# Block 1's strips asked for during the set-up, and VectorE's first turns reordered round the tables

### What is the reference?

```python
def reference(x, L0_conv_weights, L0_conv_bias):
    # for each of the 15 partitions of {row in, col in, row out, col out}:
    #   Y += einsum(...)  e.g. X itself, X transposed, row sums, column sums,
    #   the diagonal, the total; spread over rows, columns, all, or the diagonal
    #   ... mixed over channels by weights[i], divided by N per summed axis
    #   return Y + sum(bias)
    x = x + _L0_conv_ref(_gn(x), L0_conv_weights, L0_conv_bias)
    return x
```

### What does the change do?

On SyncE, block 1's strips are issued behind block 0's first rows as soon as the ring's tiles have been read, without waiting for the tables: channels 8 to 15 in full, channels 0 to 7 without their first three of eight column groups (where `vec`, `full` and `middle` lie). ScalarE issues those three groups in block 0 after unit 2, once all four splits are done; half 1 thus counts eight DMAs more. On VectorE turn 0 moves ahead of the wait for the summed variance, and turns 2 and 3 move behind the tables and the release of the set-up; turn 1 stays ahead of them.

```diff
--- before.py
+++ after.py
@@ -51,6 +51,8 @@
 LEAD = 4
 STRIPS_NEXT = {5: range(0, 4), 6: range(4, 8), 7: range(8, 12)}
 STRIPS_LATE = range(12, 16)
+CLEAR_B = 3
+SPLIT_STRIPS = C8 * 16
 PIECE_DMAS = Q * 16
 PIECE_STORES = C * 16
 ALL_DIRECT = BLOCKS * PIECES // 2 * PIECE_STORES
@@ -257,9 +259,9 @@
             eng.dma_start(piece_side(mixed_flat, LOWER, kk, rr),
                           direct_dram(x, at_block, kk, rr)).then_inc(direct_loaded[kk % 2], 16)
 
-        def load_strips(eng, at_block, par, cs):
+        def load_strips(eng, at_block, par, cs, bs=slice(0, SB)):
             for c in cs:
-                eng.dma_start(channel_side(UPPER, par, c), channel_dram(x, at_block, c)).then_inc(turned_loaded[par], 16)
+                eng.dma_start(channel_side(UPPER, par, c)[:, bs], channel_dram(x, at_block, c)[:, bs]).then_inc(turned_loaded[par], 16)
 
         block = ctx.enter_context(nc.Block())
 
@@ -300,9 +302,10 @@
             for kk in range(2):
                 for rr in range(Q):
                     load_rows(sp, first, kk, rr)
-            sp.wait_ge(tables_summed, 1)
-            sp.wait_ge(along_ready, 4)
-            load_strips(sp, block_of(1, False), 1, range(C))
+            sp.wait_ge(rows_read, TILES1)
+            sp.wait_ge(cols_read, TILES1)
+            load_strips(sp, block_of(1, False), 1, range(C8, C))
+            load_strips(sp, block_of(1, False), 1, range(C8), slice(CLEAR_B, SB))
 
             def block_rows(p, diag=False, next_diag=False, last=False):
                 here = place(sp, p, diag)
@@ -456,6 +459,9 @@
                         one = nc.scalar.activation(result[:, lo:lo + B], banks[:, m, :], ACT.Identity,
                                                    bias=per_row_now[:, par, k * M_UNIT + m:k * M_UNIT + m + 1])
                     one.then_inc(evacuated, 1)
+                    if k == 2 and first:
+                        act.wait_ge(along_ready, 4)
+                        load_strips(act, following, 1 - par, range(C8), slice(0, CLEAR_B))
                     if k == 0 and not first and left > 1:
                         load_strips(act, following, 1 - par, STRIPS_LATE)
                     elif k >= min(STRIPS_NEXT) and left > 2:
@@ -628,7 +634,7 @@
             def turn(p, par, k, piece_freed=True):
 
                 if k == 0:
-                    dve.wait_ge(turned_loaded[par], p * (STRIP_DMAS // 2) + (STRIP_DMAS // 2 * (2 - par)))
+                    dve.wait_ge(turned_loaded[par], p * (STRIP_DMAS // 2) + (STRIP_DMAS // 2 * (2 - par) + par * SPLIT_STRIPS))
                 if k % 2 == 0 and piece_freed:
                     dve.wait_ge(mixed, p * UNITS + k - 2)
                 v.transpose(unit_side(mixed_flat, UPPER, k), unit_strips(UPPER, par, k)).then_inc(turned_ready, 1)
@@ -647,6 +653,7 @@
                                  g_mean.unsqueeze(2).to_broadcast([P, GROUPS, PER_GROUP]), ALU.subtract))
             link(v.tensor_tensor(centred, centred, centred, ALU.mult))
             v.tensor_tensor(centred, centred, row_stats[:, 1, :], ALU.add).then_inc(spread_ready, 1)
+            turn(0, 0, 0, piece_freed=False)
             dve.wait_ge(var_summed, 1)
             link(v.tensor_reduce(g_var, psum[:, 6, 0:TILES1].rearrange("p (k t) -> p k t", t=PER_GROUP), AX_X, ALU.add))
             v.tensor_scalar(g_var, g_var, 1.0 / PER_GROUP, EPS, ALU.mult, ALU.add).then_inc(var_ready, 1)
@@ -691,17 +698,11 @@
                 v.tensor_tensor(along[64:96, cols], full[64:96, cols], middle[64:96, cols], ALU.subtract).then_inc(along_ready, 1)
                 dve.wait_ge(along_ready, j + 1)
 
-            def turn_first(k):
-                turn(0, 0, k, piece_freed=False)
-
-
-            turn_first(0)
             split(0)
             split(1)
             dve.wait_ge(full_copied, 4)
             v.memset(col(60), 0.0).then_inc(evacuated, 1)
-            for k in range(1, LEAD):
-                turn_first(k)
+            turn(0, 0, 1, piece_freed=False)
             dve.wait_ge(tables_summed, 1)
             v.tensor_copy(col(22), psum[:, 6, 0:1])
             link(v.tensor_copy(col(23, H, base=UPPER), psum[UPPER:P, 7, 0:1]))
@@ -709,6 +710,8 @@
             v.tensor_scalar_add(on_diag[UPPER:P, :], psum[UPPER:P, 5, :], col(23, H, base=UPPER)).then_inc(evacuated, 1)
             v.memset(col(61), 0.0).then_inc(taken, FREE)
             v.memset(col(62), 0.0).then_inc(setup_done, 1)
+            for k in range(2, LEAD):
+                turn(0, 0, k, piece_freed=False)
 
 
             def add_diagonal(p, k):
```

### What does the profiler show before the change?

One profiled execution on the slowest core, in us unless ns is written; L12 is line 12 of the kernel. 1 busy time (PEld: TensorE's weight loads), 2 busy tenths in 40 slices (PEclk: granted clock), 3 DMA queues, 4 the chain that ended last, 5 costly groups with the idle time before them and its releaser, 6 DMA issues.

```text
span 2943.0 us, 31570 instructions
## 1 busy us (share of the span) xinstructions
PE 1977.9 (67%) x5594; PEld 686.1 (23%) x5594; DVE 2398.3 (81%) x2102; ACT 1287.0 (44%) x2840; POOL 1699.0 (58%) x2756
## 2 busy tenths in 40 slices
PE   5666666665767667666676676666766776777775
PEld 0000000012322222222232222222222222222222
DVE  7777777768898999998998999999999997555553
ACT  5566566652443333434344334333433343444443
POOL 0000000002687777877777787877877788666777
PEclk7666666667888888887887887888887888888888
DMA  9999999997799999999999999999999999999997
GB/s 404 421 421 421 421 422 422 421 354 147 208 277 259 279 269 243 271 266 266 265 279 250 265 270 273 275 277 263 269 266 274 259 296 267 221 221 216 219 205 125
DMA packets 571652, 842.34 MB, mean 286 GB/s; under 512 B 178190, under 2 KB 473102, under 8 KB 538766
## 3 DMA queue, kind: packets, MB, share of 16 engines
q1 hardware_dynamic: 202384, 428.17, 43.8%
q0 software_dynamic: 220160, 270.38, 36.3%
q10 hardware_dynamic: 148990, 142.68, 16.3%
HBM read 570.75 MB, written 268.44 MB: 285 GB/s over the span
## 4 chain that ended last, share of the span: by engine, by line
issue 48%; DMA 21%; ACT 11%; POOL 6%; ACTq 5%; POOLq 3%; PE 3%; DVE 1%; SPq 1%; DVEq 0%
DMA turned<-in_x 12%; DMA out<-result 7%; ACT mixed_in L404 6%; POOL out L340 5%; ACTq L262 4%; ACT result L456 4%; POOLq L340 3%; PE psum L542 2%; DMA mixed_in<-in_x 2%; POOL out L344 1%; SPq L257 1%; ACT mixed_in L399 1%; DVE mixed_in L634 0%; POOLq L344 0%; PE psum L548 0%
## 5 line engine op out<-in xcount | busy, mean ns | idle before, releaser
L340 POOL DMA_DIRECT2D out<-result x2304 | 1435.2, 623 | 1095.8 <-ACT result L456 782.7
L542 PE MATMUL psum<-mixed_in,mix 128*128 128x512 f32 x2304 | 1296.6, 715 | 698.7 <-ACT result L456 461.6
L456 ACT ACTIVATE result<-psum,per_row_now 128x256 f32<-128x256 f32 x2304 | 862.5, 502 | 1208.2 <-DMA out<-result 733.6
L634 DVE STREAM_TRANSPOSE mixed_in<-turned 64x2048 f32<-64x2048 f32 x288 | 1058.0, 3674 | 7.1
L733 DVE STREAM_TRANSPOSE turned<-result 64x2048 f32<-64x2048 f32 x224 | 824.3, 3680 | 117.4 <-ACT result L456 71.3
L542 PEld LDWEIGHTS psum<-mixed_in,mix 128*128 128x128 f32 x2304 | 514.5, 231 | 1361.5 <-issue 1238.2
L489 PE MATMUL psum<-turned,result 128*32 128x512 f32 x2048 | 424.2, 918 | 217.0 <-DMA turned<-in_x 217.0
L589 DVE BATCH_NORM_STATS2 result<-turned 128x6 f32<-128x512 f32 x640 | 394.6, 679 | 0.0
L344 POOL DMA_DIRECT2D out<-turned x448 | 263.7, 589 | 140.8 <-issue 120.2
L548 PE MATMUL psum<-along_now,spread 96*128 96x512 bf16 x1152 | 297.0, 379 | 7.3 <-ACT along_now L432 7.3
L399 ACT ACTIVATE mixed_in<-turned 128x2048 bf16<-128x2048 f32 x96 | 183.3, 1910 | 229.7 <-DMA turned<-in_x 229.7
(11 more groups left out here) (94 smaller groups left out, 111.8 us busy)
## 6 DMA issues: line engine op xcount, KB each, us to landing
turned<-in_x SPq DMA_DIRECT2D x256, 1024.0 KB, 14.3
mixed_in<-in_x SPq DMA_DIRECT2D x576, 256.0 KB, 9.7
out<-result POOLq DMA_DIRECT2D x2304, 64.0 KB, 6.7
turned<-in_x ACTq DMA_DIRECT2D x544, 256.0 KB, 10.5
out<-turned POOLq DMA_DIRECT2D x448, 256.0 KB, 7.5
turned<-in_x SPq DMA_DIRECT2D x32, 256.0 KB, 11.5
result<-in_weights ACTq DMA_DIRECT2D x31, 1.0 KB, 5.9
result<-in_consts SPq DMA_DIRECT2D x1, 290.5 KB, 5.3
```

The lines of the kernel that those rows point to most:

```text
L340: pool.dma_start(rows, slot.rearrange("p (m s) -> p m s", s=B)).then_inc(direct_stored[kk % 2], 16)
L456: one = nc.scalar.activation(result[:, lo:lo + B], banks[:, m, :], ACT.Identity, bias=per_row_now[:, par, k * M_UNIT + m:k * M_UNIT + m + 1])
L542: nc.tensor.matmul(banks[j], mix[:, :], mixed_flat[:, lo:lo + BANK], start=True, stop=False, skip_group_check=True)
L634: v.transpose(unit_side(mixed_flat, UPPER, k), unit_strips(UPPER, par, k)).then_inc(turned_ready, 1)
```

### How long did it take before?

| what | value |
|---|---|
| time, median of 3 runs (lowest to highest) | 2932.68 us (2932.34 to 2936.91) |
| the profiled execution: its time, its span | 2944.65 us, 2943.0 us |
| busy share: VectorE, TensorE, GpSimd, ScalarE | 81%, 67%, 58%, 44% |
| one 64x2048 transpose of `turn` (L634) / `turn_back` (L733), mean | 3674 ns / 3680 ns |
| idle time of VectorE before `turn_back` in all 28 pair blocks | 117.4 us, of which 71.3 for ScalarE's results |
| TensorE's wait for the rows of block 0's third piece, in the chain of waits | 14.50 us from 719.58 us on |

### What did the forecast say?

It took VectorE's chain, row loads and DMA engines to count at the seam, with DMA share 0.98 mid-pass. VectorE's 16.1 less 5 gives about 11 us; with 12.5 us less DMA debt, a 12 us gain: 2920.5 us, range 2910 to 2931.

### What happened to the run time?

Run time went up by 2.3%.

| | before | after |
|---|---|---|
| time, median (lowest to highest) | 2934.8 us (2932.34 to 2955.1, 4 runs) | 3007.62 us (2998.94 to 3008.24, 4 runs) |
| the profiled execution: its time, its span | 2944.65 us, 2943.0 us | 2998.94 us, 2997.3 us |
| packets of the instruction queue (q14) in the span | 100 | 155 |

The kernel became slower: the ratio is 1.0226, with a 95% interval of 1.0176 to 1.0275 (the medians are 2.5% apart). The kernel before has one run more here than in the table ahead of the prediction. No engine's busy time grew to speak of: VectorE was busy for 2398.3 us before and 2396.5 us after, ScalarE for 1287.0 and 1290.1.

A forecast was written before the change was run, and what follows sets the result against it.

The forecast's parts named there:

- VectorE's 16 us of idle time before block 0's fifth turn back will go: At the seam before the pair blocks, earlier strips remove VectorE's whole 16.13 us of idle time until 744.48 us.
- Turn 0 will be held until about 667 us for the strips: In the set-up, VectorE waits for block 0's strips; variance goes on 6.2 us late, first turn back about 5 late.
- The two give about 11 us: On VectorE at the seam, 16.1 us of idle time removed less 5 us of delay: about 11 us gained.
- The DMA debt: In the middle of the pass, DMA work left shrinks by about 3.4 MB at 268 GB/s, given as 12.5 us.
- the head start: The time gained at the seam should last through the pair blocks to the end: 12 us.
- That rival: Held turn 0 costs 6 us and the pass's full DMA queues take back the rest: 2937 us; no separate chance given.

### Why was the prediction wrong?

**The main cause, shown.** The change made the kernel 2.3% slower (a ratio of 1.0226; medians of 3007.62 us against 2934.8) because it put eight DMA instructions into ScalarE's straight code. That moved ScalarE's loop over the pair blocks, whose work the diff does not touch, from instruction 313 to 321 of its program. At the new place code of the loop is fetched again after every branch back: the instruction queue carries 155 packets where it carried 100, five more for each of the eleven branches. After each branch ScalarE stands for 5.65 us (median) instead of 0.24, and an instruction packet ends inside that hole every time, 1.2 to 1.3 us before ScalarE goes on; three activations later it stands again, for 2.5 to 6.4 us. VectorE, which waits for ScalarE's results, falls back with it, by 66.7 us from block 2 to block 27 or about 6 us for each branch back. The old kernel with nothing but eight idle instructions ahead of that loop was 2.6% slower (3016.73 us against 2944.59), and the whole change with 24 more, which move the loop to another place, was 0.5% faster than the kernel before (a ratio of 0.9948, 0.992 to 0.9977).

The Trainium skill, "Runtime: NRT & Kernel Launch", section "Instruction fetch mechanics", says that a taken branch whose target is outside the sequencer's current window of two pages has to wait for a DMA fetch of the target's page. The trace agrees: the hole right behind the branch, 5.65 us against 0.24, comes with the added instruction packets and goes with them. Which code the sequencer holds at the branch, no run here shows.

**Step by step.**

- *VectorE's 16 us of idle time before block 0's fifth turn back will go.* Right: that turn back starts at 734.65 us instead of 744.48, with no wait ahead of it. Block 1's strips filled the empty stretch, and the rows behind them were asked for at 699.36 us instead of 711.04.
- *Turn 0 will be held until about 667 us for the strips, and the first turn back comes about 5 us late.* Right in kind and nearly in size: it was held until 668.58, so the variance went on 7.8 us late and not 6.2; TensorE's tables were waited for 2.1 us, where about 2.5 were forecast; the first turn back came at 705.08 us instead of 698.92, 6.2 us late.
- *The two give about 11 us.* Nearly: 16.1 less 6.2 is 9.9, and block 1's first turn back came 9.9 us early (764.37 instead of 774.31 us). That it was 11.1 at block 2 is in part luck: a wait of 1.09 us that VectorE had in block 1 before went too, and no term of the sum stood for it.
- *The DMA debt shrinks too, so the head start lasts to the end and the kernel gains 12 us.* This is the step that failed. Instead of keeping the head start, the changed kernel lost 66.7 us between block 2 and block 27. The step held only for the work that the engines and queues are given, and the prediction put the cost of where that work's instructions lie at nothing: in the event 5.65 us behind each of ScalarE's branches back, and the second hole. With the loop moved on by 24 instructions the head start does last, as far as one profile shows: 10.6 us at block 2, 9.2 us at block 27. The ratio of 0.9948 is about 15 us on 2944.59 (7 to 24), where 12 were forecast. (The debt itself, 3.4 MB at 268 GB/s, is 12.7 us and not 12.5; nothing hangs on it.)
- *If it goes the other way, then because the held turn 0 costs its 6 us and full DMA queues take back the rest, at 2937 us.* That rival was the wrong one. The DMA share in the middle of the pass fell only from 0.98 to 0.95, yet the rate fell from 268 to 252 GB/s: a high share did not mean that the DMA engines set the pace. Moving ScalarE's loop by eight idle instructions gave the same fall with the old transfers (253 GB/s).

What stays open: at which places the loop is fetched anew. Three were tried (it begins at instruction 313, 321 or 345), and only 321 is bad. The second hole, at the same instruction in every round, would fit a border between two fetched pieces of code there; that is argued, not shown.

### What carries over to other kernels?

Before you judge an edit, ask what it does to the place of the loops behind it on the same engine; straight code of a few instructions ahead of a loop can cost more than what it does. In the profile, look for more packets on the instruction queue, and for idle time of the kind "issue" that comes once a round, right behind the loop's branch. If you find it, move the loop by some idle instructions and measure again before you blame or praise the edit.

### What did the runs show of the hardware?

Eight instructions ahead of it changed a loop of 279 from one whose branch back costs ScalarE 0.24 us into one where it costs 5.65, with a second hole of 2.5 to 6.4 us behind it, and 32 changed nothing. GpSimd's loop, 505 instructions in the compiled program, has the same hole in every kernel here: a median of 5.77 us from the branch to the next record before the change and 5.88 after it, and in the kernel before an instruction packet ends 1.2 to 1.4 us ahead of that record each time. What that hole costs was not tried. The three others have none (VectorE 0.19, TensorE 0.27, SyncE 0.28 us, all medians of the kernel before).
